# Other-path stage with three row rounds in flight, rows rebuilt from x, and bounds-checked row transfers in an eight-core retention and routed-transformer kernel

## The chip, the cores and the metric

One Trainium2 chip, all 8 cores. The time of a run is the device time of the slowest core in microseconds (us). Cores do not talk to each other: each takes one share of one sequence, and the slowest share is the result.

## The reference, cut to what matters

Four sequences of 2048 tokens, 2048 channels, float32. Two results are multiplied and added to the input:

```python
xn = layernorm(x)
s = retention(xn) @ w_proj
d = argmax(xn @ w_router.T)
out0 = xn + simple_bias
out1 = xn + xn @ w_down.T @ w_up.T
out2 = transformer_layer(xn)
g = silu(where(d == 0, out0, where(d == 1, out1, out2)))
return x + s * g
```

`retention` is causal attention with rotary and decay factors, a group norm and a gate. The transformer layer has full causal attention over all tokens of the sequence (keys and values of every token, queries only for tokens with `d == 2`) and a feed-forward part of 8192. About a third of the tokens take path 2. Counted from the inputs: 455 of the 1280 tokens of core 0 (181, 129 and 145 in its three ranges), 280 of the 768 of core 7 (133 and 147).

## The kernel before, in words

Each sequence belongs to two cores. An even core (role 0, names `a_...`) owns the first 10 tiles of 128 tokens, an odd core (role 1, names `b_...`) the last 6 tiles, and computes keys and values for the 10 tiles to its left too. Every engine has its own program, written out by hand, and runs it strictly in order; semaphores join them. `L` is the number of tiles to the left (0 or 10), `OT` the own tiles (10 or 6). SP issues most row transfers, POOL issues the weights (a unit of 128x2048, float32 in HBM, cast to bf16 on the way into a slot of `ring`) and all indirect transfers.

The stages, with the engine functions that the change touches:

1. Stage 0 and 1 (`..._s0`, `..._s1`): layer norm, router, retention, gate. For path 2 the tokens are put into slots, range by range (`dve_slots`, L1344): slot positions `gx` (the row of the token that sits in the slot, 0 where the slot is empty) and `oi` (the row of the output that the slot goes back to). A range has as many slots as tokens, so some two thirds of them are empty and stand behind the filled ones. Rows of xn are gathered into slots by `pool_extra` and transposed into `xs`.
2. Stage 3 (`pe_s3` L1413, `act_s3`, `dve_s3`, `sp_s3`): the projection and the paths 0 and 1. It runs in rounds n = 0 to 4*OT-1; round n is one piece of 512 columns of one tile of 128 rows (40 rounds in role 0, 24 in role 1). In a round PE makes the path-1 product `u` (one matmul, L1426) and the projection `pj` (16 matmuls, L1437); DVE makes `z = xn*kp + u` (L1473); ACT makes `g = silu(z)` (L1451) and copies the projection into `so` (L1459); DVE makes `sx = so*g` (L1482) and `yo = x + sx` (L1487). SP stores `so` to `s_rows` (L1540) and `yo` to `out` (L1543), then loads the rows of xn (`xnp`, L1528) and of x (`xp`, L1530) of round n+3 into one of three buffers each. Between these steps DVE and ACT scale the layer's normed input, a share of it each round (`norm_steps`: DVE L1508, ACT L1516).
3. The query stage (`pe_q`), attention with key and value projections (`pe_s4`), the output projection with residual (stage 5: `dve_s5` adds residual rows `xr`, L1983, which SP loads from `xs_rows` into three buffers, L2036), and the feed-forward part (stage 6, L2062: 64 first and 64 second weight units, four blocks of 16 each).
4. The way back: `pool_rows` gathers the rows of `s_rows` for the slots into `sv` (L2223); it stands in POOL's queue ahead of the last eight weight units, L2167. For each group of channel tiles in `BACK` and each tile of slots, PE transposes (L2083), DVE multiplies with `sv` into a buffer `y` (L2139), and POOL adds it to the rows of `out` by an indirect transfer (L2235). Empty slots go to rows beyond the core's own (`out` has 2560 rows, of which the host reads the first 1280 or 768). There are 30 such transfers in role 0 and 18 in role 1.

In POOL's list each weight unit waits for the last use of its slot; the units of the projection are `("PJ", p, q)`, those of the queries `("FQ", h)`. Unit PJ p=2 takes the slots of PJ p=0 when that column block is done, and so on, so four units are issued together after rounds 10, 20, 30 and 40 of role 0.

Of the kernel before, what the change touches and what calls it, by code (L numbers as in the profile page):

```python
# [21 lines left out]
EPS = 1e-5  # L22
BACK = [(0, 8), (8, 12), (12, 16)]
# [406 lines left out]
class Bufs:  # L430


    def __init__(self, nc, r, tag, ps):
# [24 lines left out]
        self.gx = m.new("gx", [P, OT], U32)  # L458
        self.oi = m.new("oi", [P, 3, OT], U32)
# [90 lines left out]
        self.g = [m.new(f"g{i}", [P, 512], BF16) for i in range(2)]  # L550
# [6 lines left out]
        self.xp = [m.new(f"xp{i}", [P, 512], F32) for i in range(3)]  # L557
        self.xnp = [m.new(f"xnp{i}", [P, 512], BF16) for i in range(3)]
        self.yo = [m.new(f"yo{i}", [P, 512], F32) for i in range(3)]
# [39 lines left out]
        if L:  # L599
            m.top = z3  # L600
            self.xr = [m.new(f"xr{i}", [P, W], BF16) for i in range(3)]
            assert m.top <= z3d
            m.top = zh
        else:
            m.top = z3
            far.append(m.new("ring9", [P, C], BF16))
            assert m.top <= z3d
            m.top = z3d
        self.xc = [m.new(f"xc{i}", [P, W], BF16) for i in range(3)]
        self.xq = [m.new(f"xq{i}", [P, W], BF16) for i in range(3)]  # L610
        if L == 0:
            self.xr = [m.new(f"xr{i}", [P, 768], BF16) for i in range(1, 3)]
# [7 lines left out]
        if L == 0:  # L620
            self.xr = [m.new("xr0", [P, 768], BF16)] + self.xr
        else:
# [23 lines left out]
class Body:  # L646
# [696 lines left out]
    def dve_slots(self, dve, m, k):  # L1343
# [14 lines left out]
        def to(t):  # L1358
# [4 lines left out]
        dve.tensor_scalar(to(b.val), col(2), -1.0, 1.0, op0=ALU.mult,  # L1363
# [4 lines left out]
        v = b.val[:, t0:t0 + nt]  # L1368
        dve.wait_ge(s["dve"], c.at("dve", ("dx", (k, 2))))
        dve.scalar_tensor_tensor(v, b.cf[:, F_KCOL + t0:F_KCOL + t0 + nt], float(r.OWN), v, op0=ALU.add,  # L1370
                                 op1=ALU.mult).then_inc(s["dve"], c.up("dve", ("dx", (k, 5))))
        dve.wait_ge(s["dve"], c.at("dve", ("dx", (k, 5))))
        i4 = b.id4[:, t0:t0 + nt]
        dve.tensor_tensor(i4, b.idf[:, t0:t0 + nt], v, op=ALU.add).then_inc(s["dve"], c.up("dve", ("dx", (k, 6))))
        dve.wait_ge(s["dve"], c.at("dve", ("dx", (k, 6))))
# [38 lines left out]
    def pe_s3(self, pe):  # L1414
# [5 lines left out]
        pe.wait_ge(s["tsd"], c.at("tsd", r.pidx[("TS", r.OT - 1, 1)]))  # L1420
        for p in range(4):
            for t in range(r.OT):
                n = p * r.OT + t
                if n >= 2:
                    pe.wait_ge(s["z"], c.at("z", n - 2))
                pe.matmul(b.ps[3 + n % 2][:], b.lrm[:, t * P:(t + 1) * P],  # L1426
                          b.wup[:, p * 512:(p + 1) * 512], start=True,
                          stop=True).then_inc(s["u"], c.up("u", n))
# [13 lines left out]
    def act_s3(self, act):  # L1442
# [3 lines left out]
        k = 0  # L1446
        for n in range(N):
            act.wait_ge(s["z"], c.at("z", n))
            if n >= 2:
                act.wait_ge(s["sgd"], c.at("sgd", n - 2))  # L1450
            act.activation(b.g[n % 2][:], b.z[n % 2][:], AF.Silu).then_inc(s["gl"], c.up("gl", n))  # L1451
            while k < len(todo) * (n + 1) // N:
                self.act_norm(act, k, todo[k])
                k += 1
# [4 lines left out]
            act.activation(b.so[n % 3][:], b.ps[n % 3][:], AF.Copy).then_inc(s["scp"], c.up("scp", n))  # L1459

    def dve_s3(self, dve):
# [4 lines left out]
        for n in range(N):  # L1466
            x = n % 3
            dve.wait_ge(s["u"], c.at("u", n))
            dve.wait_ge(s["xl%d" % x], c.at("xl%d" % x, n))
# [3 lines left out]
            dve.scalar_tensor_tensor(b.z[n % 2][:], b.xnp[x][:], b.kp[:, st:st + 1], b.ps[3 + n % 2][:],  # L1473
                                     op0=ALU.mult, op1=ALU.add).then_inc(s["z"], c.up("z", n))
            while k < len(todo) * (n + 1) // N:
                self.dve_norm(dve, k, todo[k])
                k += 1
# [4 lines left out]
            dve.tensor_tensor(b.sx[:], b.so[x][:], b.g[n % 2][:], op=ALU.mult  # L1482
                              ).then_inc(s["sgd"], c.up("sgd", n))
            dve.wait_ge(s["sgd"], c.at("sgd", n))
            if n >= 3:
                dve.wait_ge(s["out%d" % x], c.at("out%d" % x, n - 3))
# [1014 lines left out]
```

## Time and profile before

| what | us |
|---|---|
| median of 3 runs (all of them: 2092.64, 2096.35, 2194.91) | 2096.35 |
| the profiled execution | 2089.17 |
| its span on the slowest core (core 7) | 2087.4 |
| core 0 (the slowest of role 0) | 2078.6 |

The span runs from the first to the last instruction of a core; the execution's own time is 1.8 us more. The two roles run different programs of nearly the same length, so both have to be read. Times within a core are counted from its span's start.

### The profile page before, as it was taken

The page shows a single profiled execution, that of the slowest core. Times are in us where ns is not written, and L with a number is a line of the kernel's source. Part 1 is how long each engine was busy: PE and PEld are TensorE (multiplying, and loading weights), DVE is VectorE, ACT ScalarE, POOL GpSimd, SP SyncE. Part 2 cuts the span into 40 slices and gives each one's busy share as a digit, 9 for nine tenths or more (in the row PEclk, how much of TensorE's full clock was granted, in tenths as well). Part 3 has the DMA queues.
Part 4 walks back from the last instruction along what each step waited for, and adds up shares of the span by engine and source line. Part 5 has one row for each costly group of instructions (what it writes and reads, how often), then busy time and mean ns, then how long its engine had stood idle before and what let it go on. Part 6 is the DMA issues. An engine that isn't in the chain of part 4 may idle for free.

```text
span 2087.4 us, 34351 instructions; the slowest of 8 cores (2052.2 to 2087.4 us)
## 1 busy us (share of the span) xinstructions
PE 1763.5 (84%) x14027; PEld 1105.3 (53%) x14029; DVE 876.8 (42%) x1655; ACT 695.4 (33%) x1355; POOL 223.5 (11%) x381
## 2 busy tenths in 40 slices
PE   1899999998988888667999999999999759988833
PEld 1454444445555554226445555555555659987733
DVE  3858444457777535654322222222222362223023
ACT  2520000002222524554124454454567553320311
POOL 0000000000000110001010010011000112221204
PEclk9999999999999999889999999999999769999976
DMA  7975151436564557989345455458532666999997
GB/s 201 288 205 162 45 113 31 104 86 141 128 142 102 94 109 190 194 163 166 64 81 91 81 116 88 81 92 161 92 61 45 138 146 131 218 214 215 218 160 103
DMA packets 79767, 274.38 MB, mean 131 GB/s; under 512 B 9554, under 2 KB 19794, under 8 KB 75506
## 3 DMA queue, kind: packets, MB, share of 16 engines
q0 software_dynamic: 47776, 193.62, 50.8%
q1 hardware_dynamic: 31540, 77.63, 12.2%
q8 instruction: 115, 1.88, 0.4%
q10 hardware_dynamic: 288, 0.86, 0.1%
q14 instruction: 48, 0.39, 0.1%
HBM read 401.70 MB, written 51.38 MB: 217 GB/s over the span
## 4 chain that ended last, share of the span: by engine, by line
PE 38%; DMA 14%; DVE 6%; ACT 4%; issue 3%; another core or an unknown queue 0%; POOL 0%; SPq 0%; DVEq 0%; ACTq 0%; POOLq 0%
PE ps L1664 11%; PE ps L1660 10%; PE ps L2062 9%; DMA b_ring<-wu 5%; DMA b_xp<-x_all 3%; DMA b_xr<-xs_rows 2%; DMA out_own<-b_y,b_oi 2%; PE ps L1022 1%; PE ps L1718 1%; PE ps L1720 1%; PE ps L1743 1%; PE ps L1745 1%; DVE b_fk L1865 1%; ACT b_xn L1516 1%; DVE b_vg L1870 1%
## 5 line engine op out<-in xcount | busy, mean ns | idle before, releaser
L727 PE MATMUL ps<-b_ring,b_xn 128*128 128x512 bf16 x1664 | 372.9, 382 | 3.2 <-DVE b_kl L796 3.2
L1808 ACT ACTIVATE b_pb<-ps 128x384 bf16<-128x384 f32 x464 | 220.1, 488 | 290.1 <-PE ps L1720 236.3
L1022 PE MATMUL ps<-b_xn,b_ring 128*128 128x256 bf16 (+1 forms) x1536 | 266.0, 328 | 1.5 <-DVE b_v L814 1.5
L2167 POOL DMA_DIRECT2D b_ring<-wu x233 | 124.6, 542 | 1322.8 <-PE ps L727 382.6
L1664 PE MATMUL ps<-b_ring,b_xn 128*128 128x512 bf16 x1024 | 249.8, 379 | 19.1 <-DVE b_vg L1870 13.0
L1660 PE MATMUL ps<-b_xn,b_ring 128*128 128x512 bf16 x1024 | 258.3, 379 | 7.1 <-DVE b_fk L1865 5.1
L727 PEld LDWEIGHTS ps<-b_ring,b_xn 128*128 128x128 bf16 x1664 | 161.4, 99 | 191.8 <-issue 11.6
L1022 PEld LDWEIGHTS ps<-b_xn,b_ring 128*128 128x128 bf16 x1536 | 150.3, 99 | 93.2 <-DVE b_v L814 2.0
L2120 DVE TENSOR_TENSOR b_x<-ps,b_x 128x384 f32<-128x384 f32 x128 | 70.7, 557 | 230.9 <-PE ps L2062 226.2
L2062 PE MATMUL ps<-b_h,b_ring 128*128 128x0 bf16 x2048 | 136.8, 230 | 33.0 <-DMA b_ring<-wu 29.1
L2062 PE MATMUL ps<-b_x2n,b_ring 128*128 128x0 bf16 x2048 | 134.7, 230 | 29.2 <-ACT b_h L2098 13.5
L1664 PEld LDWEIGHTS ps<-b_ring,b_xn 128*128 128x128 bf16 x1024 | 92.5, 98 | 112.4 <-DVE b_vg L1870 21.3
L2062 PEld LDWEIGHTS ps<-b_h,b_ring 128*128 128x128 bf16 x2048 | 132.5, 101 | 36.1 <-issue 31.9
L2062 PEld LDWEIGHTS ps<-b_x2n,b_ring 128*128 128x128 bf16 x2048 | 130.9, 100 | 32.8 <-ACT b_h L2098 24.0
L1660 PEld LDWEIGHTS ps<-b_xn,b_ring 128*128 128x128 bf16 x1024 | 91.0, 98 | 83.6 <-DVE b_fk L1865 11.3
L2098 ACT ACTIVATE b_h<-ps 128x384 bf16<-128x384 f32 x128 | 62.4, 492 | 181.3 <-PE ps L2062 181.1
L1870 DVE CAST b_vg<-ps 128x512 bf16<-128x512 f32 x64 | 44.1, 690 | 163.3 <-PE ps L1664 163.3
L1718 PE MATMUL ps<-b_q,b_fk 128*128 128x0 bf16 x464 | 105.2, 227 | 7.0 <-ACT b_pb L1808 3.0
L1865 DVE CAST b_fk<-ps 128x512 bf16<-128x512 f32 x64 | 44.1, 690 | 156.2 <-PE ps L1660 156.2
L771 ACT ACTIVATE b_sl<-ps 128x512 bf16<-128x512 f32 x4 | 2.4, 597 | 309.2 <-PE ps L708 309.2
L1720 PE MATMUL ps<-b_qrow,b_bl 128*128 128x0 bf16 x464 | 105.0, 226 | 0.0
L1743 PE MATMUL ps<-b_pb,b_vg 128*128 128x0 bf16 x464 | 104.8, 226 | 0.2 <-ACT b_pb L1808 0.2
(204 smaller groups left out, 2245.9 us busy)
## 6 DMA issues: line engine op xcount, KB each, us to landing
b_ring<-wu POOLq DMA_DIRECT2D x233, 512.0 KB, 11.2
wb<-wu POOLq DMA_DIRECT2D x56, 512.0 KB, 7.0
b_ring<-wb POOLq DMA_DIRECT2D x56, 512.0 KB, 40.2
b_xb<-x_all SPq DMA_DIRECT2D x22, 1024.0 KB, 13.1
b_tab<-tabf SPq DMA_DIRECT2D x16, 768.0 KB, 5.8
b_tk<-tabk SPq DMA_DIRECT2D x40, 256.0 KB, 6.4
b_xp<-x_all SPq DMA_DIRECT2D x24, 256.0 KB, 8.9
out_own<-b_yo SPq DMA_DIRECT2D x24, 256.0 KB, 6.8
```

The costliest lines, as they stand in the source:

```text
L727: i = pe.matmul(b.ps[n % 4][:], b.xn[:, ct, t * P:(t + 1) * P], w[:, (ct % 4) * 512:(ct % 4) * 512 + 512], start=(ct == 0), stop=(ct == CT ...
L1022: i = pe.matmul(ps[:, 0:cw], wt[:, ct * P:(ct + 1) * P], b.xn[:, ct, r.L * P + c0:r.L * P + c0 + cw], start=(ct == 0), stop=(ct == CT - 1))
L1660: i = pe.matmul(ps[:, 0:cw], wt[:, ct * P:(ct + 1) * P], b.xn[:, ct, c0:c0 + cw], start=(ct == 0), stop=(ct == CT - 1))
L1664: i = pe.matmul(ps[:], b.xn[:, ct, x[2] * P:(x[2] + 1) * P], wt[:, (ct % 4) * 512:(ct % 4) * 512 + 512], start=(ct == 0), stop=(ct == CT - 1))
L1718: pe.matmul(sc, b.fk[h % 2][:, j * P:(j + 1) * P], self.width(b.q[:, h, c0:c0 + cw], k), start=True, stop=False)
L1720: i = pe.matmul(sc, b.bl[h % 2][:], self.width(b.qrow[:, c0:c0 + cw], k), start=False, stop=o < 0)
L1743: pe.matmul(self.width(b.ps[4 + g % 2][:, 0:cw], k), b.vg[(h // 4) % 2][:, j, (h % 4) * P:(h % 4 + 1) * P], p, start=(j == 0), stop=end)
L1808: act.activation(b.pb[ti % 6][:, 0:cw], b.ps[2 + ti % 2][:, 0:cw], AF.Exp).then_inc(s["ex"], c.up("ex", ti))
L1865: dve.tensor_copy(b.fk[h % 2][:, c0:c0 + cw], ps[:, 0:cw]).then_inc(s["ke"], c.up("ke", m))
L2062: i = pe.matmul(self.width(ps[:, 0:cw], k), wt[:, kt * P:(kt + 1) * P], self.width(rhs, k), start=(kt == 0), stop=(kt == CT - 1))
L2120: dve.tensor_tensor(x2, b.ps[n % 6][:, 0:cw], x2, op=ALU.add).then_inc(s["f2e"], c.up("f2e", n))
L2167: pool.dma_start(out=b.ring[slot][:], in_=w_in).then_inc(s[w], c.up(w, key, 16))
```

## The change

Stage 3: xn rows are no longer loaded. ACT makes them from the x rows that are loaded anyway (`rows(n)`: one ACTIVATE with scale and bias per row). There are six x buffers; the output is added in place in them, and the `yo` buffers are gone. `g` has three buffers. PE makes `u` two rounds ahead, DVE makes `z` two rounds ahead and the output one round behind, ACT makes silu one and the xn rows three rounds ahead. SP loads four rounds ahead at the start and then, in round n, issues the store of `so`, the store of the output of round n-1, and the load of round n+4. Before the units PJ (p from 2 on) and FQ 0 to 3, POOL also waits for a round within the column block. Stage 5: four (role 0) or six (role 1) residual buffers in place of three; in role 0 the first load waits for the end of the attention too. The way back: an empty slot gets the index 1,000,000, and both indirect transfers carry a bound and skip indices above it; `out` has 1280 rows.

```diff
+SKIP = 1.0e6
-        dve.tensor_scalar(to(b.val), col(2), -1.0, 1.0, op0=ALU.mult,
+        dve.tensor_scalar(to(b.val), col(2), -SKIP, SKIP, op0=ALU.mult,
                           op1=ALU.add).then_inc(s["dve"], c.up("dve", ("dx", (k, 2))))
...
+        def rows(n):
+            if n >= N:
+                return
+            t = r.L + n % r.OT
+            act.wait_ge(s["xl%d" % (n % 6)], c.at("xl%d" % (n % 6), n))
+            act.activation(b.xnp[n % 2][:], b.xp[n % 6][:], AF.Identity, bias=b.nm[:, t:t + 1],
+                           scale=b.rs[:, t:t + 1]).then_inc(s["xa"], c.up("xa", n))
...
+        rows(0)
+        rows(1)
+        silu(0)
+        rows(2)
         for n in range(N):
...
+            silu(n + 1)
+            rows(n + 3)
+            while k < len(todo) * n // N:
                 self.act_norm(act, k, todo[k])
                 k += 1
             act.wait_ge(s["pj"], c.at("pj", n))
...
             act.activation(b.so[n % 3][:], b.ps[n % 3][:], AF.Copy).then_inc(s["scp"], c.up("scp", n))
...
+        gate(0)
+        gate(1)
+        for n in range(N):
+            gate(n + 2)
+            out(n - 1)
+            while k < len(todo) * (n + 1) // N:
+                self.dve_norm(dve, k, todo[k])
+                k += 1
+        out(N - 1)
...
         def load(n):
             p, t = divmod(n, r.OT)
-            x = n % 3
-            if n >= 3:
-                sp.wait_ge(s["z"], c.at("z", n - 3))
-                sp.wait_ge(s["yd"], c.at("yd", n - 3))
-            sp.dma_start(out=b.xnp[x][:], in_=d["xn_rows"][t * P:(t + 1) * P, p * 512:(p + 1) * 512]
-                         ).then_inc(s["xl%d" % x], c.up("xl%d" % x, ("n", n), 16))
+            x = n % 6
+            if n >= 6:
+                sp.wait_ge(s["out%d" % x], c.at("out%d" % x, n - 6))
             sp.dma_start(out=b.xp[x][:], in_=d["x_all"][(r.L + t) * P:(r.L + t + 1) * P,
                                                        p * 512:(p + 1) * 512]
                          ).then_inc(s["xl%d" % x], c.up("xl%d" % x, n, 16))
...
-        for n in range(min(3, N)):
+        for n in range(4):
             load(n)
         for n in range(N):
...
             sp.dma_start(out=d["s_rows"][t * P:(t + 1) * P, p * 512:(p + 1) * 512], in_=b.so[x][:]
                          ).then_inc(s["so%d" % x], c.up("so%d" % x, n, 16))
...
+            if n:
+                store(n - 1)
+            if n + 4 < N:
+                load(n + 4)
+        store(N - 1)
...
-            elif q == 1 and r.L == 0:
+            elif q == (4 if r.L else 0):
                 sp.wait_ge(s["cx"], c.at("cx", H * r.NR - 1))
...
+            if key[0] == "PJ" and key[1] >= 2 or key[0] == "FQ" and key[1] < 4:
+                p, q = key[1:] if key[0] == "PJ" else (4, key[1])
+                if q:
+                    n = (p - 1) * r.OT + (q * r.OT + 3) // 4 - 1
+                    pool.wait_ge(s["pj"], c.at("pj", n))
...
-                in_offset=bass.IndirectOffsetOnAxis(ap=b.gx[:, st:st + 1], axis=0)
+                in_offset=bass.IndirectOffsetOnAxis(ap=b.si[:, st:st + 1], axis=0),
+                bounds_check=self.srows, oob_is_err=False
             ).then_inc(s["sv"], c.up("sv", st, 16))
...
-            in_=b.y[n % len(b.y)][:, 0:w], in_offset=None, compute_op=ALU.add
+            in_=b.y[n % len(b.y)][:, 0:w], in_offset=None, compute_op=ALU.add,
+            bounds_check=self.orows[g], oob_is_err=False
```

On ACT, two rounds of stage 3 in role 0 (`a_so` is the projection's copy, `a_g` the silu, `a_xn<-a_xn` the norm share) read before:

```order
L1459 ACTIVATE a_so2_155<-ps2 128x512 [waits s_sgd,s_so2,s_pj]
L1451 ACTIVATE a_g1_151<-a_z1_149 128x512 [waits s_sgd,s_z]
L1516 ACTIVATE a_xn_87<-a_xn_87,a_cf_49 128x512 [waits s_dn]
L1459 ACTIVATE a_so0_153<-ps0 128x512 [waits s_sgd,s_so0,s_pj]
L1451 ACTIVATE a_g0_150<-a_z0_148 128x512 [waits s_sgd,s_z]
L1516 ACTIVATE a_xn_87<-a_xn_87,a_cf_49 128x512 [waits s_dn] x2
```

The same place on ACT in the changed kernel, with the xn rows `a_xnp` made from the loaded x rows `a_xp`:

```order
L1488 ACTIVATE a_so2_157<-ps2 128x512 [waits s_sgd,s_so2,s_pj]
L1472 ACTIVATE a_g1_152<-a_z0_149 128x512 [waits s_sgd,s_z]
L1463 ACTIVATE a_xnp0_164<-a_xp0_158,a_nm_55,a_rs_53 128x512 [waits s_xl0]
L1560 ACTIVATE a_xn_88<-a_xn_88,a_cf_49 128x512 [waits s_dn] x2
L1488 ACTIVATE a_so0_155<-ps0 128x512 [waits s_sgd,s_so0,s_pj]
```

One instruction more stands in each round, between silu and the norm share, and it waits for the landing of an x load (semaphore `s_xl0`), here that of buffer 0; the copy into `a_so0_155` stands behind it.

On SP, the same stage in role 0 (`a_xnp` and `a_xp` are the row loads, `a_yo` the output) read before:

```order
L1540 DMA s_rows<-a_so0_153 128x512 [waits s_scp]
L1543 DMA out_own<-a_yo0_162 128x512 [waits s_yd]
L1528 DMA a_xnp0_159<-xn_rows 128x512 [waits s_yd,s_z]
L1530 DMA a_xp0_156<-x_all 128x512
L1540 DMA s_rows<-a_so1_154 128x512 [waits s_scp]
```

SP at the same place in the changed kernel, with the copies of the ACT rows above:

```order
L1588 DMA s_rows<-a_so2_157 128x512 [waits s_scp]
L1579 DMA out_own<-a_xp1_159 128x512 [waits s_yd]
L1571 DMA a_xp0_158<-x_all 128x512 [waits s_out0]
L1588 DMA s_rows<-a_so0_155 128x512 [waits s_scp]
```

The load into `a_xp0_158` now stands behind the store of `a_so2_157`, which waits for ACT's copy of that round (`s_scp`), and behind the store of the previous round's output; the next store of `so` waits for the copy `a_so0_155`.

## Rows read from the trace of the kernel before

**Rows 1.** Cores: span and granted clock of each core.
```profile
core 0: 2078.6 us, clock 0.955
...
core 2: 2052.2 us, clock 0.954
...
core 7: 2087.4 us, clock 0.953
```

**Rows 2.** Stretches of core 0: length, busy time by engine, clock, DMA share, GB/s.
```profile
core 0: us, PE busy (x) PEld busy (x) DVE busy (x) ACT busy (x) POOL busy (x), PEclk, DMA share, GB/s
736.00:959.00 223.00, 170.03 (x742) 73.92 (x757) 123.95 (x189) 96.84 (x149) 9.54 (x18) 0.92 0.81 190
...
1587.00:1940.00 353.00, 352.14 (x5300) 351.90 (x5301) 86.72 (x145) 100.90 (x193) 59.41 (x113) 0.99 0.99 165
1940.00:1988.00 48.00, 30.61 (x433) 30.07 (x431) 17.61 (x29) 13.94 (x25) 13.78 (x18) 0.82 1.00 186
1988.00:2070.00 82.00, 40.77 (x480) 37.53 (x480) 35.11 (x50) 11.76 (x24) 46.37 (x30) 0.75 1.05 151
```

**Rows 3.** Line L1459 (copy of the projection) of core 0, then of core 7.
```profile
L1459 ACT ACTIVATE a_so<-ps x40: 573/577/579, 755.8 to 957.6; 128x512 bf16<-128x512 f32 x40
...
L1459 ACT ACTIVATE b_so<-ps x24: 577/577/580, 808.2 to 955.4; 128x512 bf16<-128x512 f32 x24
```

**Rows 4.** Line L1530 (load of x rows) of core 0.
```profile
L1530 SPq DMA_DIRECT2D a_xp<-x_all x40: 432/452/1677, 737.5 to 948.1; - x40
...
  DVE a_z L1473: 37.6, 8
...
DMA to landing us min/median/max: 3.7/6.0/18.2
```

**Rows 5.** Groups by shape in 736 to 959 of core 0.
```profile
L1437 PE MATMUL ps<-a_ring,a_yn 128*128 128x512 bf16 x627 | 156.3, 403 | 4.0 <-DVE a_z L1473 3.2 <-issue 0.2
...
L1451 ACT ACTIVATE a_g<-a_z 128x512 bf16<-128x512 bf16 x40 | 25.2, 630 | 112.8 <-DVE a_z L1473 112.8
...
L1516 ACT ACTIVATE a_xn<-a_xn,a_cf 128x512 bf16<-128x512 bf16 x32 | 22.4, 722 | 0.7
L1516 ACT ACTIVATE a_xs<-a_xs,a_cf 128x1280 bf16<-128x1280 bf16 x16 | 21.8, 1362 | 8.9 <-DVE a_xs L1508 8.3
...
L1516 ACT ACTIVATE a_xn<-a_xn,a_cf 128x256 bf16<-128x256 bf16 x16 | 7.3, 492 | 0.0
```

**Rows 6.** SP's queue in order of time, one round of core 0.
```profile
768.21 0.32 SPq L1540 DMA_DIRECT2D s_rows<-a_so  x1
769.40 0.34 SPq L1543 DMA_DIRECT2D out_own<-a_yo  x1
769.83 0.38 SPq L1528 DMA_DIRECT2D a_xnp<-xn_rows  x1
770.25 0.45 SPq L1530 DMA_DIRECT2D a_xp<-x_all  x1
```

**Rows 7.** Line L2036 (residual rows) of core 0, then of core 7: who waited, landing.
```profile
  DVE a_x L1983: 16.3, 9
...
DMA to landing us min/median/max: 2.0/4.1/10.1
...
  DVE b_x L1983: 30.5, 16
```

**Rows 8.** Groups on ACT in 780 to 960 of core 7: the norm shares.
```profile
L1516 ACT ACTIVATE b_xn<-b_xn,b_cf 128x512 bf16<-128x512 bf16 x64 | 43.5, 722 | 0.6
...
L1516 ACT ACTIVATE b_xs<-b_xs,b_cf 128x768 bf16<-128x768 bf16 x16 | 14.9, 935 | 1.5 <-DVE b_xs L1508 1.5
```

**Rows 9.** DMA queues of core 0 in 736 to 959.
```profile
q0 software_dynamic: 2069, 7.56, 20.3%
...
a_ring<-wu POOLq DMA_DIRECT2D x18, 512.0 KB, 13.9
```

**Rows 10.** Groups in 1940 to 1988 of core 0; gather L2223; scatter L2235.
```profile
L2062 PE MATMUL ps<-a_h,a_ring 128*128 128x0 bf16 x416 | 29.9, 238 | 16.4 <-DMA a_ring<-wu 15.6 <-issue 0.8
...
L2223 POOL DMA_INDIRECT a_sv<-s_rows,a_gx x10: 937/941/998, 1939.9 to 1951.2; - x10
...
L2235 POOL DMA_INDIRECT out_own<-a_y,a_oi x30: 1539/1541/1642, 1988.1 to 2060.8; - x30
...
DMA to landing us min/median/max: 5.6/10.0/21.9
```

**Rows 11.** Chain of core 0, end: start, length, what.
```profile
2058.99 1.54 POOL out_own L2235
2060.53 0.30 issue
2060.84 1.54 POOL out_own L2235
```

**Rows 12.** Core 7: gather L2223, then scatter L2235.
```profile
L2223 POOL DMA_INDIRECT b_sv<-s_rows,b_gx x6: 937/937/993, 1969.5 to 1975.7; - x6
...
L2235 POOL DMA_INDIRECT out_own<-b_y,b_oi x18: 1547/1554/1654, 2018.0 to 2075.2; - x18
```

More of the change, by code:

```diff
@@ L549, in __init__ @@
         self.z = [m.new(f"z{i}", [P, 512], BF16) for i in range(2)]
-        self.g = [m.new(f"g{i}", [P, 512], BF16) for i in range(2)]
+        self.g = [m.new(f"g{i}", [P, 512], BF16) for i in range(3)]
+        assert m.top <= z3e
         m.top = gap
@@ L556, in __init__ @@
         self.so += [m.new(f"so{i}", [P, 512], BF16) for i in range(1, 3)]
-        self.xp = [m.new(f"xp{i}", [P, 512], F32) for i in range(3)]
-        self.xnp = [m.new(f"xnp{i}", [P, 512], BF16) for i in range(3)]
-        self.yo = [m.new(f"yo{i}", [P, 512], F32) for i in range(3)]
+        self.xp = [m.new(f"xp{i}", [P, 512], F32) for i in range(6)]
+        self.xnp = [m.new(f"xnp{i}", [P, 512], BF16) for i in range(2)]
         m.top = z2
@@ L600, in __init__ @@
             m.top = z3
-            self.xr = [m.new(f"xr{i}", [P, W], BF16) for i in range(3)]
+            self.xr = [m.new(f"xr{i}", [P, W], BF16) for i in range(4)]
             assert m.top <= z3d
+            m.top = z3d
+            self.xr += [m.new(f"xr{i}", [P, W], BF16) for i in range(4, 6)]
+            assert m.top <= zh
             m.top = zh
@@ L611, in __init__ @@
         if L == 0:
-            self.xr = [m.new(f"xr{i}", [P, 768], BF16) for i in range(1, 3)]
+            self.xr = [m.new(f"xr{i}", [P, 768], BF16) for i in range(4)]
             assert m.top <= zp
@@ L1465, in dve_s3, with gate @@
         k = 0
-        for n in range(N):
-            x = n % 3
+        def gate(n):
+            if n >= N:
+                return
             dve.wait_ge(s["u"], c.at("u", n))
-            dve.wait_ge(s["xl%d" % x], c.at("xl%d" % x, n))
+            dve.wait_ge(s["xa"], c.at("xa", n))
             if n >= 2:
@@ L1532, in load, with store @@
                          ).then_inc(s["xl%d" % x], c.up("xl%d" % x, n, 16))
-        for n in range(min(3, N)):
+        def store(n):
+            p, t = divmod(n, r.OT)
+            x = n % 6
+            sp.wait_ge(s["yd"], c.at("yd", n))
+            sp.dma_start(out=d["out"][t * P:(t + 1) * P, p * 512:(p + 1) * 512], in_=b.xp[x][:]
+                         ).then_inc(s["out%d" % x], c.up("out%d" % x, n, 16))
+        for n in range(4):
             load(n)
@@ L1691, in rows_landed @@
             e.wait_ge(s["so%d" % x], c.at("so%d" % x, n))
+        for x in range(6):
+            n = max(q for q in range(N) if q % 6 == x)
             e.wait_ge(s["out%d" % x], c.at("out%d" % x, n))
@@ L2145, in pool_units @@
         last = {}
+        self.srows = pool.to_reg(r.OWN - 1)
+        rows = {CT // (ct1 - ct0) * r.OWN - 1 for ct0, ct1 in BACK}
+        rows = {n: pool.to_reg(n) for n in sorted(rows)}
+        self.orows = [rows[CT // (ct1 - ct0) * r.OWN - 1] for ct0, ct1 in BACK]
         for u, (src, slot, rel) in enumerate(r.units):
@@ L2274, in sp @@
         self.sp_s5(sp)
-        for x in range(3):
-            n = max(q for q in range(4 * r.OT) if q % 3 == x)
+        for x in range(6):
+            n = max(q for q in range(4 * r.OT) if q % 6 == x)
             sp.wait_ge(s["out%d" % x], c.at("out%d" % x, n))
```

92 lines of the change are left out of this document (48 added, 44 removed).

## The prediction
> **What bounds the kernel now.** I read the spans of the cores first. Core 7 ends last at 2087.4 us, but core 0, of the other role, is only 8.8 us behind it [rows 1]. So both programs have to be costed, and a saving in one role alone is worth 8.8 us at most. The other cores of role 0 lie lower, as core 2 does; core 0 has the most path-2 tokens. I follow core 0.
>
> Next I read the busy times by stretch [rows 2]. In the long feed-forward stretch (1587 to 1940) PE is busy 352.1 of 353 us, so nothing that the change touches can be gained there. Three stretches are left in which PE isn't full: stage 3 (736 to 959, PE 170 of 223 us), the end of the feed-forward with the gather of the `s_rows` (1940 to 1988, 30.6 of 48), and the way back (1988 to 2070, 40.8 of 82). Stage 5 lies between them; its waits are read from the line of the residual rows.
>
> Stage 3. The copy of the projection runs once per round, so its first and last start give the pace: (957.6 - 755.8)/40 = 5.05 us per round in core 0, and (955.4 - 808.2)/24 = 6.1 us in core 7 [rows 3]. What stretches a round is, first, the x load: it lands 3.7 to 18.2 us after its issue, 6.0 in the median, and `z` on DVE waits 37.6 us for it in eight of the 40 rounds [rows 4]. PE needs only 156.3/40 = 3.9 us for a round, and ACT isn't the limit: it idles 112.8 us before silu, all of it put down to `z` [rows 5].
>
> **Stage 3, role 0.** Removed: 40 xn loads, and `z`'s wait for them. Added: 40 row operations on ACT. No row shows one, but ACT's operations on 128x512 take 0.577 us (the copy) [rows 3] to 0.722 us (the norm share) [rows 5]; I take 0.65, near the silu's 0.630. That alone is 26 us on an engine that is busy 96.8 of 223 us [rows 2], and wouldn't be felt.
>
> What decides is where it stands. After the copy of round n, ACT does silu of n+2, the row operation of n+4, the norm share, and the copy of round n+1. The row operation waits for x load n+4. SP issues this load in round n behind the store of `so`, which waits for the copy of round n, and behind the output store. So the text says four rounds ahead, but the load can't leave before the copy of round n, and ACT has only one silu to do before it needs it. The latency, hidden by three rounds before, stands in ACT's loop once per round. Behind the waiting row operation are the norm share and the copy of round n+1, for which SP's next store and next load wait: a closed loop.
>
> One round of it: two issues ahead of the load, 0.44 us each by the distance from start to start (769.40, 769.83, 770.25), 0.87 together [rows 6]; the latency L; the row operation 0.65; the norm share (22.4 + 21.8 + 7.3)/40 = 1.29 [rows 5]; the copy 0.58. That is 3.4 + L, and the silu lies inside L. PE's 3.9 us and DVE (123.9 us busy of 223 before) lie beside it [rows 2].
>
> L is the term that matters. The nearest row is the same load before: 3.7 at least, 6.0 in the median [rows 4]. Before, an xn load of the same round goes ahead of it and up to three rounds are in flight; afterwards only the two stores just issued are. I take 4.0, close to the least. The ends: 2.0, the shortest landing of the smaller residual loads on the same queue [rows 7], and 6.0.
>
> The first four loads leave at the start, so 36 rounds are 7.4 us and four are 3.9: 282 us against 201.8, **+80**. With L = 2.0 it is 36 x 5.4 + 16 = 210, +8; with L = 6.0 it is 354, +152.
>
> Beside this row, the Trainium skill ("DMA: Bandwidth & Descriptors", Rules for kernel authors) says to issue a DMA early, compute, and wait for its semaphore late; by that rule the change does in effect the opposite. Its section on the anatomy of a DMA puts about 2.0 us of fixed time and the bytes at 436 GB/s, for a transfer that GpSimd issues; for 262,144 bytes that would be 2.6 us as an estimate, and the term +30 instead of +80. The row's least is 3.7 us, so the trace speaks for the longer time.
>
> **Stage 3, role 1.** The norm share is larger there, (43.5 + 14.9)/24 = 2.4 us per round [rows 8], so a round is 4.5 + L = 8.5, and the first four, with their loads sent ahead, about 5: 20 x 8.5 + 4 x 5 = 190 against 147, +43.
>
> **Weights.** POOL now issues the projection's later units one by one through a column block, and the first four query units likewise. A unit costs 0.203 x 223/18 = 2.5 us of all 16 DMA engines and lands 13.9 us after its issue in the median [rows 9]. Each is needed two or more rounds, about 15 us, after its new issue. I cost the move at nothing; rounds of 7.4 us hide it. If they were 5 us, a unit could be late by some us.
>
> **Stage 5.** In core 0 residual rows cost 16.3 us of waits in nine places, in core 7 30.5 us in 16; they land in 4.1 us in the median [rows 7]. Four buffers instead of three take perhaps a third in core 0, **-5** (0 to -16). Six in core 7 take most, -25.
>
> **Gather.** Ten gathers of 128 rows run from 1939.9 to 1951.2, and PE then waits 15.6 us for a weight [rows 10] in a stretch in which the DMA share is 1.00 [rows 2]. With 455 of 1280 places filled, about two thirds of the bytes go, and the weights behind them come sooner: **-15** (0 to -16).
>
> **Way back.** The first of 30 transfers starts at 1988.1, the last at 2060.84 [rows 10, 11]; it lands about 2070, and 8.5 us of ending follow. In between the DMA share is 1.05 [rows 2], and landings reach 21.9 us. With empty places skipped the bytes are a third, and POOL is the limit: one issue is 1.54 + 0.30 = 1.84 us [rows 11], so 29 x 1.84 and a landing at its least of 5.6 us: 59 us for 82, **-23**. What POOL pays for an issue with a bound no row shows: the gather's 0.94 is the nearest below, the longest of these transfers, 1.64 [rows 10], and half a microsecond for the comparison, say 2.1, above. I keep 1.54, the same operation; the ends are -18 and +17 us. DVE and PE (35 and 41 us busy there) fit beneath 59.
>
> In core 7 18 transfers take 57 us from first to last start [rows 12]; at 1.85 and a landing of 4 to 6 they take 37 or so in all, against 63 with the last landing: -26. Leaving what it gains at its six gathers, core 7 is 2087.4 + 43 - 25 - 26 = 2079.
>
> **Sum.** Core 0: 2078.6 + 80 - 5 - 15 - 23 = 2115.6, so role 0 sets the end. The profiled execution was 1.8 us over its span: 2117.4 against 2089.2. The two near runs shown lay 3.5 and 7.2 us above the profiled execution, so I add 3: **2120**. A difference of 2% (below 2054 or above 2138) is about what a measurement can tell from no change.
>
> **Rivals.**
> A, the forecast: the load's latency in ACT's loop, paid back in part on the way back. 2080 to 2140 for L from 3 to 4.5.
> B, short latency: with no xn loads and fewer bytes in flight, L is 2.5, a little above the least [rows 7]; then 36 x 5.9 + 16 = 228, +27. If skipped places also shorten POOL's issue to the gather's 0.94, -18 more: 2078.6 + 27 - 43 - 18 + 4.8 = 2049. For it: half of the traffic that disturbed these loads is gone. Against: not one of 40 loads before landed under 3.7 us, early ones included [rows 4].
> C, slower: the weight units, now spread over the rounds, meet the exposed loads. Twelve units fall into rounds 10 to 39. Each takes 2.5 us of every DMA engine [rows 9], and a load that comes behind one waits for it in full, as nothing covers it any longer: 12 x 2.5 = 30, 2150. It decides if over half of them meet a load. For it: the landings up to 18.2 us before. Against: four units in a row before did the same harm, and L = 4.0 is already above the least.
> D, the skipping saves no time: the engines handle a place without a token as before, or the issue grows by what the bytes save. Then the gather's 15 and the way back's 23 are missing: 2158. For it: POOL's issue of 1.84 us was already 55 of the 82 us. Against: the DMA share of 1.05 there [rows 2].
>
> **How the numbers follow.** A 0.57, B 0.16, C 0.15, D 0.12. Within A some 0.04 lie beyond 2138. Faster by over 2%: most of B, 0.14. Slower: C, D and this tail, 0.30. Same: 0.56. The range leaves out the lowest part of B and the highest of C and D with L above 4.5: 2055 to 2165.
>
> **What would show it.** Right: in core 0 the copies of the projection 7 us or more apart, ACT's idle time in front of the row operation put down to the x load, some 4 us each, with landings of 3.5 to 5 us. PE's wait before the last weights gone, the transfers of the way back 1.84 us apart without waits between, core 0 the slowest. Wrong: rounds of 5 us or less (the load isn't awaited: the order of ACT or SP was read wrongly), L under 3 us, or transfers over 2 us apart.

## The result, and the profile after

The changed kernel takes 2158.86 us (median of four runs, 2154.85 to 2291.26); the kernel before took 2098.63 us in the same comparison. The ratio is 1.029, 95% interval 1.0251 to 1.033: slower. One run of each kernel (2291.26 and 2194.91 us) fell into a slower state of the chip; the ratios here and below leave such runs out, and so do the times of the experiments. The forecast of 2120 us had the sign of the move and the slower core right, and the time lies inside the range, but the likeliest case was a change within 2%, and it wasn't one.

The profiled execution by cores (they answer to [rows 1]; the even cores are role 0):

```profile
core 0: 2153.0 us, clock 0.948
core 1: 2076.1 us, clock 0.958
core 2: 2135.1 us, clock 0.945
...
core 7: 2078.6 us, clock 0.958
```

Role 0 lost: core 0 ends 74.4 us later than before. Role 1 gained: core 7 ends 8.8 us earlier. That points to a stage that weighs more in the role with more rounds.

The stretches of core 0 that answer to [rows 2]: stage 3, then gather to first transfer of the way back, then from there to the end. The columns are the length, the busy time and count of PE, PE's weight loads, DVE, ACT and POOL, then clock, DMA share and GB/s.

```profile
736.00:1068.00 332.00, 204.40 (x733) 79.19 (x749) 127.03 (x189) 120.68 (x188) 8.46 (x17) 0.85 0.47 112
2045.00:2086.00 41.00, 34.32 (x443) 31.62 (x441) 17.61 (x29) 14.56 (x25) 14.46 (x19) 0.88 0.89 175
2086.00:2153.00 67.00, 33.76 (x480) 30.87 (x478) 35.08 (x50) 12.09 (x24) 46.37 (x30) 0.78 0.44 59
```

Stage 3 is 332 us instead of 223. No engine's work grew by that: ACT, with 40 instructions more, is busy 120.7 us, 24 more than before; PE is busy 34 us more, as the projection's matrix products took 453 ns each instead of 403, at a mean granted clock of 0.85 instead of 0.92. PE, DVE, ACT and the DMA engines (share 0.47 instead of 0.81) are all idle for a large part. A stretch in which everything idles suggests a loop of waits, and the next views show it. First the line of the projection's copy in core 0 and in core 7 (compare [rows 3]), then the lines of the x load (compare [rows 4]) and of the new row operation, both of core 0:

```profile
L1488 ACT ACTIVATE a_so<-ps x40: 572/574/597, 762.8 to 1066.1; 128x512 bf16<-128x512 f32 x40
...
L1488 ACT ACTIVATE b_so<-ps x24: 570/573/597, 808.1 to 1000.7; 128x512 bf16<-128x512 f32 x24
```

```profile
L1571 SPq DMA_DIRECT2D a_xp<-x_all x40: 332/458/1532, 737.6 to 1052.0; - x40
...
  ACT a_xnp L1463: 199.7, 37
...
DMA to landing us min/median/max: 3.1/4.8/16.8
```

```profile
L1463 ACT ACTIVATE a_xnp<-a_xp,a_nm,a_rs x40: 798/812/814, 754.4 to 1057.8; 128x512 bf16<-128x512 f32 x40
```

The copies take 303.3 us instead of 201.8 in core 0 and 192.6 instead of 147.2 in core 7. ACT, which waited for `z` before, now waits 199.7 us in front of the row operation, in 37 of the 40 rounds, and each time for an x load. The row operation takes 0.81 us.

One round in the chain of waits of core 0 (start, length, what):

```profile
814.27 0.49 ACT a_so L1488
814.76 0.02 issue
814.77 0.32 SPq L1588
815.09 0.04 issue
815.14 0.43 SPq L1579
815.57 0.04 issue
815.61 3.23 DMA a_xp<-x_all
818.84 0.02 issue
818.87 0.04 ACT a_xnp L1463
...
819.59 2.60 ACT a_xs L1560 x2
822.18 0.49 ACT a_so L1488
```

The rows show a closed ring: copy, two stores on SP, load, landing, row operation, norm share, copy. The landing is 3.23 us here, a short one. Worked out from the records of rounds 2 to 35 of core 0, the means are 0.93 us from the copy's end to the load's issue, 4.78 to its landing, 0.81 for the row operation, 1.07 from there to the next copy and 0.57 for that: 8.16 us, against 8.19 measured from copy to copy.

Where PE waited 15.6 us for the last weights before [rows 10], it no longer waits for a weight in the stretch from 2045 to 2086 of core 0:

```profile
L2114 PE MATMUL ps<-a_h,a_ring 128*128 128x0 bf16 x424 | 33.5, 243 | 5.7 <-issue 5.6
```

The way back in core 0, the lines of the gather and of the transfers (compare [rows 10]) and the end of the chain (compare [rows 11]):

```profile
L2284 POOL DMA_INDIRECT a_sv<-s_rows,a_si x10: 986/990/1050, 2045.7 to 2057.5; - x10
...
L2297 POOL DMA_INDIRECT out_own<-a_y,a_oi x30: 1538/1540/1648, 2086.0 to 2141.8; - x30
```

```profile
2139.94 1.54 POOL out_own L2297
2141.48 0.30 issue
2141.79 1.54 POOL out_own L2297
```

POOL's issue costs with a bound what it cost without one, 1.54 us and 0.30 between. From the first transfer to the end of the span it is now 67.0 us instead of 90.5.

### The profile page after: what moved, and what is told of

The parts are those of the page before. It is cut to its first block, busy times and chain, and to the rows that moved or that the text cites. A ratio compares the mean times of both kernels' runs of the same rounds, so it can differ in the third digit from the quotient of the medians.

```text
span 2153.0 us, 38405 instructions; the slowest of 8 cores (2065.5 to 2153.0 us)
## 1 busy us (share of the span) xinstructions
PE 1803.9 (84%) x15635; PEld 1223.1 (57%) x15766; DVE 981.0 (46%) x1828; ACT 819.9 (38%) x1638; POOL 215.2 (10%) x332
## 4 chain that ended last, share of the span: by engine, by line
PE 44%; DMA 11%; ACT 6%; DVE 5%; issue 4%; SPq 1%; POOL 1%; ACTq 0%; DVEq 0%
PE ps L2114 19%; DMA a_xp<-x_all 9%; PE ps L1712 6%; PE ps L1025 5%; PE ps L1708 5%; PE ps L1624 2%; DMA a_ring<-wu 1%; PE ps L1962 1%; ACT a_xn L1560 1%; DMA a_xr<-xs_rows 1%; DVE a_ta L2057 1%; ACT a_xs L1560 1%; PE ps L1768 1%; ACT a_so L1488 1%; POOL out_own L2297 1%
## 5 line engine op out<-in xcount | busy, mean ns | idle before, releaser
L1025 PE MATMUL ps<-a_xn,a_ring 128*128 128x512 bf16 (+1 forms) x2255 | 435.8, 346 | 6.6 <-ACT a_sg L1179 2.3
L2228 POOL DMA_DIRECT2D a_ring<-wu x276 | 146.6, 535 | 1855.6 <-PE ps L1025 421.1
L1025 PEld LDWEIGHTS ps<-a_xn,a_ring 128*128 128x128 bf16 x2304 | 225.5, 99 | 181.2 <-issue 9.5
L2114 PE MATMUL ps<-a_x2n,a_ring 128*128 128x0 bf16 x3072 | 208.1, 231 | 31.3 <-ACT a_h L2150 28.0
L1858 ACT ACTIVATE a_pb<-ps 128x384 bf16<-128x384 f32 (+1 forms) x336 | 164.7, 506 | 168.4 <-PE ps L1775 89.7
L2114 PEld LDWEIGHTS ps<-a_x2n,a_ring 128*128 128x128 bf16 x3072 | 206.6, 99 | 32.6 <-ACT a_h L2150 28.4
L2114 PE MATMUL ps<-a_h,a_ring 128*128 128x0 bf16 x3072 | 210.3, 231 | 5.7 <-issue 5.6
L1447 PE MATMUL ps<-a_ring,a_yn 128*128 128x512 bf16 x627 | 182.8, 453 | 37.4 <-ACT a_so L1488 23.2
L2114 PEld LDWEIGHTS ps<-a_h,a_ring 128*128 128x128 bf16 x3072 | 206.3, 99 | 8.2 <-issue 8.2
L1712 PE MATMUL ps<-a_ring,a_xn 128*128 128x512 bf16 x621 | 157.6, 383 | 26.4 <-DVE a_vg L1920 16.0
L1708 PE MATMUL ps<-a_xn,a_ring 128*128 128x512 bf16 (+1 forms) x749 | 165.4, 346 | 7.9 <-DVE a_fk L1915 4.6
L730 PE MATMUL ps<-a_ring,a_xn 128*128 128x512 bf16 x626 | 140.8, 384 | 0.9 <-issue 0.2
L1463 ACT ACTIVATE a_xnp<-a_xp,a_nm,a_rs 128x512 bf16<-128x512 f32 x40 | 32.4, 811 | 199.7 <-DMA a_xp<-x_all 199.7
L1708 PEld LDWEIGHTS ps<-a_xn,a_ring 128*128 128x128 bf16 x768 | 70.0, 99 | 45.9 <-DVE a_fk L1915 5.1
```

Source lines behind the costliest of these rows:

```text
L730: i = pe.matmul(b.ps[n % 4][:], b.xn[:, ct, t * P:(t + 1) * P], w[:, (ct % 4) * 512:(ct % 4) * 512 + 512], start=(ct == 0), stop=(ct == CT ...
L1025: i = pe.matmul(ps[:, 0:cw], wt[:, ct * P:(ct + 1) * P], b.xn[:, ct, r.L * P + c0:r.L * P + c0 + cw], start=(ct == 0), stop=(ct == CT - 1))
L1447: i = pe.matmul(b.ps[n % 3][:], b.yn[:, ct, t * P:(t + 1) * P], w[:, (ct % 4) * 512:(ct % 4) * 512 + 512], start=(ct == 0), stop=(ct == CT ...
L1708: i = pe.matmul(ps[:, 0:cw], wt[:, ct * P:(ct + 1) * P], b.xn[:, ct, c0:c0 + cw], start=(ct == 0), stop=(ct == CT - 1))
L1712: i = pe.matmul(ps[:], b.xn[:, ct, x[2] * P:(x[2] + 1) * P], wt[:, (ct % 4) * 512:(ct % 4) * 512 + 512], start=(ct == 0), stop=(ct == CT - 1))
L1858: act.activation(b.pb[ti % 6][:, 0:cw], b.ps[2 + ti % 2][:, 0:cw], AF.Exp).then_inc(s["ex"], c.up("ex", ti))
```

## The experiments

"Copies" is the time from the first to the last start of the projection's copy in core 0, 201.8 us in the kernel before and 303.3 in the changed one. Unless said otherwise an edit is to the changed kernel. Stage times come from the profiled execution of each; x2, x3, x4, x5, x7 and h1 rest on one execution each.

**x1, rows two rounds ahead.** It lets one turn of the ring span two rounds and leaves the loads where they are.

```diff
         rows(0)
         rows(1)
         silu(0)
-        rows(2)
         for n in range(N):
             silu(n + 1)
-            rows(n + 3)
+            rows(n + 2)
```

> The only edit: ACT makes the xn rows two rounds ahead instead of three (rows(n + 2) behind silu(n + 1)); the loads are issued where they were. Theory 1 (the load's latency stands in ACT's loop): the chain copy, load issue 0.93, landing 4.8, row operation 0.81, norm share 1.07, copy 0.57 now spans two rounds, 4.1 us per round, so PE's 3.9 and late landings set the pace: the 40 copies of core 0 take 165 to 210 us in place of 303, core 0 ends 95 to 135 us earlier, the time is 2040 to 2070 us. Theory 2 (the row operations' own work on ACT, or the traffic of six buffers, sets the round): nothing of this moves, the copies take 280 to 305 us and the time is 2140 to 2160.

Measured: 2040.05 us, ratio 0.976 to the kernel before (0.9724 to 0.9797). Copies 201.8 us; core 0 ends at 2038.2. The copies, and ACT's wait for loads, which is halved:

```profile
L1487 ACT ACTIVATE a_so<-ps x40: 571/574/597, 759.9 to 961.7; 128x512 bf16<-128x512 f32 x40
...
  DMA a_xp<-x_all: 94.2, 29
```

All 40 row operations, six buffers and all the bytes are still there, so theory 2 is out. The place of the row operation alone costs role 0 some 100 us. Copies of 201.8 lie within what was expected, but at its slow end: the new stage 3 is then no faster than the old one in role 0, and the landings have grown to 6.1 us in the mean. A turn of the ring, now two rounds, takes 10.7 us in the mean of rounds 2 to 35, so it still sets the pace.

**x2, the load ahead of the stores.**

```diff
             sp.wait_ge(s["scp"], c.at("scp", n))
+            if n + 4 < N:
+                load(n + 4)
             sp.dma_start(out=d["s_rows"]...
             if n:
                 store(n - 1)
-            if n + 4 < N:
-                load(n + 4)
```

> The only edit: in round n SP issues the load of round n+4 ahead of the two stores. Theory 1: the load leaves about 0.45 us after the copy instead of 0.93; if the bytes of the two stores that stand ahead of it in the queue are what makes the landing 4.8 us instead of the least of 3.1, it falls to 3.5 to 4.0, a round is 6.6 to 7.2 us and the copies of core 0 take 240 to 265 us. If the landing's length comes from elsewhere (weights, the transfer itself), it stays at 4.8 and only the issue is saved: 285 to 290 us. Theory 2: 300 us, unchanged.

Measured: copies 283.4 us, core 0 at 2121.0. The load leaves 0.35 us after the copy in the mean instead of 0.93, and that is all: the mean landing is 4.86 us. So the two stores ahead of the load in its queue are not what makes it 4.8.

**x3, without the spreading of the weights.**

```diff
-            if key[0] == "PJ" and key[1] >= 2 or key[0] == "FQ" and key[1] < 4:
...
-                    pool.wait_ge(s["pj"], c.at("pj", n))
```

> The only edit: POOL's extra waits ahead of the units PJ (p from 2 on) and FQ 0 to 3 are gone, so four units are issued together again. Theory 1 with units that collide with as many loads either way: mean landing 4.6 to 5.0 us, copies of core 0 in 295 to 310 us. The rival of the prediction (spread units lengthen the landings): the landing's mean falls to 4.0 or less outside the bursts, copies in 260 to 280 us, the time 20 to 40 us shorter.

Measured: copies 325.1 us in core 0 and 315.8 in the mean of the four cores of role 0, against 307.1 in the changed kernel; in role 1 207.9 against 192.7. The mean landing in core 0 is 5.5 us; the longest behind the first four is 13.5 instead of 7.5. Neither expectation held in core 0: against bunched units, spread units shorten the landings. In role 1 all four cores show it; in role 0 most of the difference is core 0's own 22 us, and the other three differ by 1 to 10. The time, 2159.2, is that of the changed kernel all the same: in core 0 the gather to the first transfer took 29.2 us here and 40.3 there.

**x4, without the skipping.** Slots, bounds and the size of `out` are those of the kernel before.

```diff
-                in_offset=bass.IndirectOffsetOnAxis(ap=b.si[:, st:st + 1], axis=0),
-                bounds_check=self.srows, oob_is_err=False
+                in_offset=bass.IndirectOffsetOnAxis(ap=b.gx[:, st:st + 1], axis=0)
...
-            bounds_check=self.orows[g], oob_is_err=False
```

> The only edit: places without a token are gathered and scattered again as in the kernel before, without a bound. Stage 3 unchanged (303 us). If the skipping saves what the prediction said: from the first transfer of the way back to the end 90 us in place of 67 in core 0, and the first transfer 8 us later, in all 25 to 32 us longer: 2180 to 2190 us. If the skipping saves nothing: 2155 to 2162 us.

Measured: 2167.93 us, core 0 at 2159.6, the slowest core (6) at 2166.1. Copies 300.2 us. Means over the four cores of role 0: 50.2 us from gather to the first transfer (34.0 with skipping) and 80.9 from there to the end (70.1); role 1: 41.8 (28.0) and 71.0 (56.7). So skipping is worth 27 us in role 0 and 28 in role 1 in these stages, close to the 25 that was the low end, and the rival that it saves nothing falls. In core 0 alone it is 16.5 us (123.8 and 107.3). The whole time missed both expectations: it moved by less than 25 us, since core 0 gained little and its stage 3 and the start of it were shorter by 7 us in this run. Where the saving comes from shows in POOL's waits on the way back of core 0, of this kernel and then of the changed one:

```profile
  DVE a_y L2193: 32.4, 15
```

```profile
  DVE a_y L2191: 8.6, 8
```

POOL waited for `y`, and DVE, which makes `y`, waited 22.8 us for transfers to land (6.7 in the changed kernel): the slower transfers held the buffers.

**h1, half the load's columns.**

```diff
-            sp.dma_start(out=b.xp[x][:], in_=d["x_all"][...p * 512:(p + 1) * 512]
+            w = 512 if n < 6 else 256
+            sp.dma_start(out=b.xp[x][:, 0:w], in_=d["x_all"][...p * 512:p * 512 + w]
```

> The changed kernel with x loads of half the columns from round 6 on (256 of 512; the other half of a buffer keeps older values, so this part of the output is left out); all else as it was. What the landing of 4.8 us is made of: if mostly the load's own bytes, the mean landing falls to 2.5 to 3.5 us and the copies of core 0 take 240 to 265 us in place of 303; if mostly a fixed time and other traffic, it stays at 4.2 to 4.7 us and the copies take 280 to 300 us.

Measured: copies 279.2 us, mean landing 4.21 us in rounds 2 to 35, the shortest 2.4.

```profile
DMA to landing us min/median/max: 2.4/4.2/18.8
```

Half the bytes take 0.6 us off, so the load's own bytes are an estimated 1.2 us of the 4.8, if both halves cost the same; the larger part is something else.

**x5, u behind the projection** (x1 with one more edit). In the changed kernel PE makes `u` two rounds ahead, and its `u` of round 2, which waits for `z` of round 0, stands ahead of the first projection: PE's first projection starts at 756 us in core 0, 741 before.

```diff
-                low(n + 2)
                 if t == 0:
...
                 i.then_inc(s["pj"], c.up("pj", n))
+                low(n + 2)
```

> The kernel x1 with one more edit: PE makes u of round n+2 behind the projection of round n, not ahead of it. In the changed kernel PE's first projection starts at 756 us in core 0 (741 before), as u of round 2 waits for z of round 0 and so for the first x load. Theory: the first copy comes at 754 to 757 us in place of 760 to 763, and the last 3 to 7 us earlier than in x1 (958 instead of 962). If the loop of loads sets the pace from the start: the last copy at 961 to 963, nothing gained.

Measured: the first copies of role 0 start at 760.8, 752.6, 752.4 and 754.9 us (759.9, 756.1, 758.0 and 759.7 in x1), so three cores of four start earlier; the last copies lie at 952.9 to 964.6 us (953.3 to 965.4). Core 0 ends at 2046.3. The early start gains nothing that shows, which fits loads that set the pace from the start.

**x6, a short loop** (x5 with the load first, as in x2, and DVE's output ahead of `z`).

```diff
-            gate(n + 2)
             out(n - 1)
+            gate(n + 2)
```

> The kernel x1 with three more edits of order: SP issues the load of round n+4 ahead of the stores of round n, DVE makes the output of round n-1 ahead of z of round n+2 (in x1 the output, and so SP's store and load behind it, waits for the row operation through z), and PE makes u of round n+2 behind the projection of round n. Theory 1: in x1 the loop copy, issue 2.06, landing 6.1, row operation 0.81, norm share 1.07, copy 0.57 over two rounds gives 5.3 us per round; with the issue at 0.1 to 0.4 it is 4.3 to 4.5 us, the copies of core 0 take 165 to 185 us in place of 201.8, core 0 ends at 2005 to 2025 us, role 1 at 1990 to 2015. The rival for what is left (the landing grows as the rounds get shorter, so that the DMA engines and not the order set the pace): landings of 7 us or more, copies in 195 to 205 us, core 0 at 2030 to 2040.

Measured: 2095.65 us, ratio 1.0053 (1.0032 to 1.0075); copies 249.6 us with landings of 4.7. Both expectations fell. SP's queue in order of time shows why:

```profile
857.37 0.33 SPq L1570 DMA_DIRECT2D a_xp<-x_all  x1
857.74 1.90 SPq L1589 DMA_DIRECT2D s_rows<-a_so  x1
859.69 0.43 SPq L1578 DMA_DIRECT2D out_own<-a_xp  x1
863.38 0.33 SPq L1570 DMA_DIRECT2D a_xp<-x_all  x1
863.75 0.43 SPq L1589 DMA_DIRECT2D s_rows<-a_so  x1
864.23 0.43 SPq L1578 DMA_DIRECT2D out_own<-a_xp  x1
869.51 0.33 SPq L1570 DMA_DIRECT2D a_xp<-x_all  x1
```

The output is made in place, so a buffer is free for the load of round n+4 only when the output of round n-2 has landed, and this output was stored one round ago. At the head of SP's queue the load waits for that landing, and the stores behind it wait with it: load, two stores, a landing, load again, 6.0 and 6.1 us in the rows above. By the records all 34 loads from round 6 on left within 0.4 us of that landing. In x2 the ring was 7.7 us long in rounds 2 to 35; 14 of the 34 loads left within 0.4 us of such a landing there too, but the mean load still left 0.35 us after the copy.

**x7, the output ahead of z, the load last again.**

> The kernel x5 (rows two rounds ahead, u behind the projection) with DVE's output of round n-1 ahead of z of round n+2; SP keeps the changed kernel's order, the load last. After x6: there the load, put first, stood at the head of SP's queue until the output of the round that had its buffer had landed, 34 of 34 loads from n=6 on left within 0.4 us of that landing, and the stores behind it waited too; one round was two issues and a landing, 0.87 + 5.6. If that is the cause, with the load last the stores leave in time: copies of core 0 in 180 to 200 us, a load issue 0.9 to 1.5 us after the copy, core 0 at 2015 to 2040. If it was the order on DVE that made x6 slow: copies in 240 to 255 us again.

Measured: copies 204.5 us, core 0 at 2040.9 in the profiled execution, the load 1.84 us after the copy in the mean. So the load's place made x6 slow, not the order on DVE; but all three figures lie just past the slow end of the first expectation, and against x1 nothing is gained. 15 of 34 loads still leave within 0.4 us of the landing that frees their buffer (19 in x1, none in the changed kernel).

**x9, rows one round ahead** (x7 with the edits below).

```diff
             out(n - 1)
-            gate(n + 2)
+            gate(n + 1)
...
-            silu(n + 1)
-            rows(n + 2)
+            rows(n + 1)
             while k < len(todo) * n // N:
...
             act.activation(b.so[n % 3][:], b.ps[n % 3][:], AF.Copy)...
+            silu(n + 1)
```

> As x7, and ACT makes the xn rows one round ahead (rows of n+1, norm share, copy of n, silu of n+1; z one round ahead), so that a load is needed three rounds after the copy that lets it go. Theory 1 carried on: copy, issue, landing 6, row operation, norm share and copy are 9.4 us over three rounds, 3.1 us per round, below PE's 3.9; stage 3 is set by PE and by bursts of weights: copies of core 0 in 160 to 185 us, core 0 at 1990 to 2020 and the time 2000 to 2025. If the DMA engines set the pace once the order doesn't: the landings grow to 7 us and more, copies in 190 to 205 us, the time 2030 to 2045.

Measured: 2022.08 us, ratio 0.9665 (0.9644 to 0.9686): faster than both kernels. Copies 182.2 us, landings 7.0 in the mean, core 0 at 2021.8. The line of the row operation:

```profile
  DMA a_xp<-x_all: 75.6, 28
```

This carries theory 1 on, with something left over: the landings grew to 7 us, as the rival had it, though the copies stayed under its 190 us. Of 34 loads 28 now leave within 0.4 us of the landing that frees their buffer, 4.5 us after the copy in the mean, and outputs take 9.3 us to land. What holds back most loads of this stage is now the buffer, and the output that has to leave it.

**b1, the skipping alone, in the kernel before.**

```diff
+                in_offset=bass.IndirectOffsetOnAxis(ap=b.si[:, st:st + 1], axis=0),
+                bounds_check=self.srows, oob_is_err=False
...
+            bounds_check=self.orows[g], oob_is_err=False
```

> The kernel before with one part of the change alone: places without a token are skipped by bound in the gather of the projection's rows and in the way back (out has 1280 rows). By what x4 showed (11 to 14 us from the first transfer of the way back to the end, 14 to 16 us between gather and that transfer): both roles end 25 to 30 us earlier, ratio 0.985 to 0.989, about 2062 us. By the prediction's terms (15 and 23 us in role 0, 26 in role 1): 0.982 to 0.987. If skipping saves nothing by itself: 0.997 to 1.003.

Measured: 2046.34 us, ratio 0.9808 (0.9783 to 0.9832), a little more than expected from x4; whether it is a full 2% stays open. Core 0 ends at 2046.5, core 7 at 2038.9; copies 201.6. From gather to the end role 0 takes 105.2 us in the mean of its cores, 144.8 in the kernel before: 40 us, where x4 gave 27. Without skipping the changed kernel needed 131.1 us for it, 14 fewer than the kernel before; what made that difference wasn't separated. This is the one part of the change whose gain was shown in the kernel before; stage 3's new order and stage 5's buffers were not run there by themselves.

**b2, skipping and spread weights, in the kernel before** (b1 and the lines that x3 removes).

> The kernel before with two parts of the change: the skipping of b1 and POOL's extra waits that spread the units PJ (p from 2 on) and FQ 0 to 3 over the rounds; stage 3 and stage 5 as before. By x3 (in the changed stage 3 the spreading is worth 9 us in role 0 and 15 us in role 1, mean of four cores each): in this stage 3, where z waits 37.6 us for loads that land after up to 18 us, copies of core 0 in 180 to 195 us in place of 201.6 and the longest landing under 12 us; 2030 to 2040 us, ratio 0.973 to 0.979. If the loads' long landings come from elsewhere: as b1, 2045 to 2050 us, ratio 0.979 to 0.984.

Measured: 2046.51 us, ratio 0.980 (0.9778 to 0.9821); copies 198.5 us in core 0 and 198.7 in the mean of role 0, the same as in b1 (198.7). The first expectation falls in its time, though its longest landing came true: 11.75 us behind the first loads instead of 17.9 in b1, but the mean went from 7.6 to 7.7. `z` waits for loads, in b1 and then in b2:

```profile
  DVE a_z L1475: 39.0, 7
```

```profile
  DVE a_z L1475: 34.7, 14
```

Few long waits have become twice as many short ones. In role 1 the copies went from 144.5 to 134.7 us in the mean, but core 0 sets the end in two executions of three.

## Why the prediction was wrong in size

The terms in core 0, predicted and measured in the two profiled executions:

| part | predicted | measured |
|---|---|---|
| stage 3, first copy to last | +80 | +101.5 |
| first copy later | 0 | +7.0 |
| query stage and attention | 0 | +1.2 |
| stage 5 | -5 | -4.0 |
| gather to first transfer | -15 | -7.8 |
| way back | -23 | -23.5 |
| sum | +37 | +74.4 |

The mechanism held. The load that is written four rounds ahead can't leave before ACT's copy, and ACT needs it right after: x1, which moves only the place at which it is needed, takes the loss away. Core 0 became the slowest core. Core 7 came out at 2078.6 us for 2079, but in part by luck. Its copies took 45 us longer (+43 predicted). From the last copy to the gather it gained 21 us (25 predicted, for stage 5), from there to the first transfer, which the prediction left out, 19 (48.5 to 29.2), and from there to the end only 13 (69.3 to 56.0) of the 26: POOL didn't set the pace there, as it waited for `y`, and so for landings, in eight places:

```profile
  DVE b_y L2191: 34.4, 8
```

**The step that failed** is "I take 4.0, close to the least" for L, the time to landing. Measured it is 4.78 in the mean, 3.1 at least. The round of 7.4 us became 8.2: 0.78 of the difference is L, 0.16 the row operation (0.81, not 0.65), 0.06 the issues; the norm share gives 0.22 back, as ACT's instructions overlap a little. Over the 36 intervals of the ring, 296.1 us for 266, that is 30 us more than predicted. The table's row is off by 21.5 us and not by 30, as the last rounds took 8 us less than predicted (below). The value was taken too near the least of the rows; the reason was that the xn load ahead of it and two of three rounds in flight would go. x2 shows that the queue's own stores ahead don't decide it, h1 that bytes are a small part. In a ring it is the mean of the landings that counts, as each one is waited for in full. Weight units are a small part too: the 11 loads of rounds 2 to 35 that left within 6 us behind the issue of a unit landed in 5.33 us in the mean, the other 23 in 4.52. What makes up the rest of the 4.8 us wasn't separated further.

The prediction's own condition for a time beyond 2138 within A, L above 4.5, came true; it had been given 0.04.

**Four fast rounds.** The prediction put them at the start; they are at the end, as ACT waits for load 4 already in the second round and runs freely once no load is left. The count of 36 was right. But from the first copy to the last there are 39 intervals, not the 40 by which the prediction divides and adds up, so three are left: 7.3 us together, for the 16 of four. The 7.0 us of a later start were not foreseen; x5 shows PE's part in it in three cores of four, and that an earlier start doesn't bring an earlier last copy once the loads set the pace.

**Gather, -15.** Right in sign, half its size in core 0. In the four cores of role 0 the stretch went from 50.4 to 34.0 us in the mean, a little more than predicted, but core 0 was one of two cores in which it was 39 to 40 us, where the other two have 28. Both lengths occur in the runs with skipping, and what chooses wasn't found; in the changed kernel the next stretch is shorter where this one is long. The reason held, as PE's wait for a weight is gone; the size in core 0 didn't. Gather and way back together were given 38 us in core 0 and brought 31 (138.7 to 107.3 us).

**Way back, -23, and stage 5, -5.** Held in core 0. In b1, too, the way back of core 0 falls from 90.5 to 67.0 us; x4 gives only 14 of these 23.5 us to the skipping, so part of the agreement may be luck. Bounds cost POOL nothing on the way back (1.54 us) and 0.05 on a gather (0.99 for 0.94); the 2.1 us of the prediction's upper end had no row behind it. POOL is the limit in core 0, 1.84 us per transfer, with 8.6 us of waits left. The residual additions of stage 5 take 69.9 us for 73.9; no run changes their buffers alone. Their wait for rows went from 16.3 us [rows 7] to 9.8:

```profile
  DVE a_x L2034: 9.8, 5
```

**Rivals.** B (short landings) is out: not one load landed under 3.1 us, and POOL's issue didn't get shorter. C has its mechanism right and its price wrong: loads behind a spread unit do land later, by 0.8 us for 11 loads, 9 us in all in core 0 (4 to 14 in the four cores of role 0) and not 30, and bunched units cost more (x3: three loads of core 0 at 12.5 us, the others at 4.9). D is out by x4 and b1. The Trainium skill ("DMA: Bandwidth & Descriptors", Rules for kernel authors) says to wait late for a DMA issued early; x1 and x9 agree: waiting one round later took 100 us off the copies in x1, and one more took 22 off in x9 (against x7). The estimate of 2.6 us from the Trainium skill's fit on the same page was well under the 4.78 measured, so its term of +30 would have been further off than +80.

## What to carry to other kernels

A prefetch is as deep as the distance between the event that lets the load go and its consumer, not as the distance between their indices: follow the loop through every queue's order, and take the mean landing for each time round. When such a loop is opened, look for the next one: here it is the buffer that is free only when its output has landed. A large edit can hold a good part and a bad one; here the skipping alone was worth 1.9%, and moving one instruction of each round, in a kernel that has the skipping too, turned a loss of 2.9% into a gain of 2.4%.

## What the runs showed of the hardware

- The landing of a 256 KB load on SP's queue was longer at a faster pace, though the bytes are the same: 4.8 us in the mean with copies of 303.3 us for 40 rounds (DMA share 0.47), 4.7 in x6 with 249.6, 6.1 in x1 with 201.8 (share 0.73), 7.0 in x9 with 182.2 (share 0.87). Here a deeper prefetch paid back part of its gain in longer landings.
- Indirect transfers with two thirds of their places out of bounds cost POOL the same issue as with all of them in bounds on the way back (1.54 us) and 0.05 us more in the gather, while the DMA share of the stretch falls from 1.05 to 0.44.
